# Value products of a windowed attention: which operand stays in the array, and where the division by the sums stands

### Which function is being tuned?

```python
# 16 heads of 64; windows of 32 queries, each sees 64 keys (the window before and its own)
sim  = jnp.einsum('bhwid,bhwjd->bhwij', q, k2) * 8.0      # 32 x 64 for each head and window
attn = jax.nn.softmax(jnp.where(mask, -max, sim), -1)     # exp(...) / sum over the 64 keys
out  = jnp.einsum('bhwij,bhwje->bhwie', attn, v2)         # 32 x 64 for each head and window
x    = out.reshape(b, n, 1024) @ Wo + x                   # Wo is 1024 x 128
```

### What does the change do?

The value products are made with the values as the stationary operand (64 keys x 64 dims) and the turned probabilities as the moving one (64 keys x 32 queries). A product then comes out as 64 dims x 32 queries, which is how `att_t` has it, so the steps O, their two tiles `att` and the semaphores of both are gone; OC copies from `out_ps` itself. Odd head pairs write their two heads to the other half of the partitions, and the rows of Wo are swapped to match on the host. The division (AN) is applied to `probs` in halves, ahead of T, so T waits for it in place of the exponentials. The lists of the steps are put in a new order, and the ring has an empty slot PAD in place of one of the steps.

```diff
 PE_ORDER = """
-S00 S01 PA0 PB0 PA1 BI WO PB1 PA2 CEN PB2 VAR NK PA3 UP0 TK PB3 S10 S11 UP1 UP2 TU T00 T01 KN0 NQ V0 KN1 V1 PV00
-PV01 T10 V2 TQ V3 T11 O00 PV10 PV11 O01 DN O10 O11
+PA0 PB0 S00 PAD S01 PA1 PB1 BI WO PA2 NK CEN PB2 VAR PA3 PB3 TK UP0 S10 S11 UP1 UP2 T00 TU NQ KN0 T01 V0 PV00
+KN1 DN PV01 V1 T10 V2 V3 T11 TQ PV10 PV11
 """
 DVE_ORDER = """
-XS M0 RB0 RA0 RA1 BI XA XB RB1 RA2 RB2 XG CK RA3 RB3 H0 M1 UC TC00 TC01 KM0 H1 H2 CQ KM1 VC1 TC10 AT0 VC3 TC11
-AT1 X
+XS RA0 RB0 M0 RA1 RB1 BI XA XB RA2 CK AN00 RB2 XG RA3 RB3 AN01 H0 M1 TC00 UC H1 H2 KM0 TC01 KM1 X AN10 CQ VC1
+TC10 AN11 VC3 TC11
 """
 ACT_ORDER = """
-E00 E01 QA0 QB0 E02 QA1 SQ QB1 LN QA2 E03 RTK LG G0 QB3 QB2 QA3 G1 G2 LE E10 E11 VC0 E12 E13 VC2 RTQ OC00 OC01
+QA0 QB0 E00 QA1 QB1 E01 E02 SQ QA2 LN E03 RTK LG G0 QB2 QA3 G1 QB3 G2 LE E10 E11 VC0 E12 E13 OC00 VC2 OC01 RTQ
 OC10 OC11
 """
-RING = [s for s in PE_ORDER if s[0] in ("PA", "PB", "TU", "KN", "V", "T", "O", "DN")]
+RING = [s for s in PE_ORDER if s[0] in ("PA", "PB", "TU", "KN", "V", "T", "DN", "PAD")]
...
                 if kind == "OC":
-                    act.wait_ge(o_made, at(g, 2 * TILES, 2 * i + c + 1))
+                    act.wait_ge(pv_ready, at(g, TILES, i + 1))
-                    nc.scalar.activation(att_t[:, 4 * c:4 * c + 4, P * i:P * (i + 1)],
-                                         bank_of(("O", i, c))[:, :].rearrange("p (j c) -> p j c", c=P), ACT.Copy
+                    nc.scalar.activation(att_t[:, :, P * i:P * (i + 1)].rearrange("p (j a) q -> p a j q", a=2)[:, c, :, :],
+                                         out_ps[c][:, :].rearrange("p (j c) -> p j c", c=P), ACT.Copy
...
-                if kind == "AT":
-                    dve.wait_ge(exp_ready, at(g, TILES * PARTS, PARTS * (i + 1)))
-                    V.reciprocal(inv_sums[i][:, :, :].rearrange("p j e -> p (j e)"), sums[i][:, :]
-                    dve.wait_ge(pv_ready, at(g, TILES, i + 1))
-                    for e in range(2):
-                        last = V.tensor_tensor(
-                            att[i][:, :, e, :], out_ps[e][:, :].rearrange("p (j d) -> p j d", d=DIM_HEAD),
-                            inv_sums[i][:, :, e:e + 1].to_broadcast([P, PAIRS, DIM_HEAD]), ALU.mult)
-                    last.then_inc(att_ready, 1)
+                if kind == "AN":
+                    i, c = s[1], s[2]
+                    part = slice(4 * c, 4 * c + 4)
+                    dve.wait_ge(exp_ready, at(g, TILES * PARTS, PARTS * i + 2 * (c + 1)))
+                    V.reciprocal(inv_sums[i][:, part, :].rearrange("p j e -> p (j e)"), sums[i][:, 8 * c:8 * c + 8]
+                    V.tensor_tensor(probs[i][:, part, :, :].rearrange("p j e k -> p (j e) k"),
+                                    probs[i][:, part, :, :].rearrange("p j e k -> p (j e) k"),
+                                    inv_sums[i][:, part, :].rearrange("p j (e o) -> p (j e) o", o=1)
+                                    .to_broadcast([P, PAIRS, KEYS]), ALU.mult).then_inc(scaled, 1)
...
                 if kind == "T":
-                    pe.wait_ge(exp_ready, at(g, TILES * PARTS, PARTS * i + 2 * (c + 1)))
+                    pe.wait_ge(scaled, at(g, 2 * TILES, 2 * i + c + 1))
...
-                if kind == "O":
-                    for j in range(4):
-                        last = pe.transpose(bank_of(s)[:, P * j:P * (j + 1)],
-                                            att[i][:, 4 * c + j, :, :].rearrange("p e k -> p (e k)"), ident[:, :])
...
                 if kind == "PV":
-                    if (i, half) == (1, 0):
-                        pe.wait_ge(att_ready, at(g, TILES, 1))
+                    if (i, c) == (1, 0):
+                        pe.wait_ge(o_copied, at(g, 2 * TILES, 2))
-                    for j in range(PAIRS // 2 * half, PAIRS // 2 * (half + 1)):
-                        for w in range(WPT):
-                            for e in range(2):
-                                last = mm(out_ps[e][WINDOW * w:WINDOW * (w + 1), DIM_HEAD * j:DIM_HEAD * (j + 1)],
-                                          pt[64 * e:64 * e + 64, j, WINDOW * w:WINDOW * (w + 1)],
-                                          v2[64 * e:64 * e + 64, WPT * i + w,
-                                                     DIM_HEAD * j:DIM_HEAD * (j + 1)],
-                                          start=True, stop=True, skip_group_check=True)
+                    for j0 in range(4 * c, 4 * c + 4, 2):
+                        for w in range(WPT):
+                            for j in (j0, j0 + 1):
+                                for e in range(2):
+                                    side, q0 = 64 * (e ^ (j % 2)), P * (j // 2) + WINDOW * w
+                                    last = mm(out_ps[j % 2][side:side + 64, q0:q0 + WINDOW],
+                                              v2[64 * e:64 * e + 64, WPT * i + w, DIM_HEAD * j:DIM_HEAD * (j + 1)],
+                                              pt[64 * e:64 * e + 64, j, WINDOW * w:WINDOW * (w + 1)],
+                                              start=True, stop=True, skip_group_check=True)
```

More of the change, by code:

```diff
@@ L188, in build @@
         pt = sb("pt", [P, PAIRS, P])
-        att = [sb(f"att{i}", [P, PAIRS, 2, DIM_HEAD]) for i in range(TILES)]
         att_t = sb("att_t", [P, PAIRS, TOKENS])
@@ L198, in build @@
         rstd = sb("rstd", [P, TOKENS])
-        xn = sb("xn", [P, TOKENS])
         xg = sb("xg", [P, TOKENS])
@@ L321, in build @@
             sem(n) for n in ("k_moved", "q_moved", "v_moved", "b1_turned", "logs_ready"))
-        s_ready, max_ready, nb_ready, exp_ready, inv_ready, t_made, t_copied, pv_ready, att_ready, o_made, o_copied = (
-            sem(n) for n in ("s_ready", "max_ready", "nb_ready", "exp_ready", "inv_ready", "t_made", "t_copied",
-                             "pv_ready", "att_ready", "o_made", "o_copied"))
+        s_ready, max_ready, nb_ready, exp_ready, inv_ready, t_made, scaled, t_copied, pv_ready, o_copied = (
+            sem(n) for n in ("s_ready", "max_ready", "nb_ready", "exp_ready", "inv_ready", "t_made", "scaled",
+                             "t_copied", "pv_ready", "o_copied"))
         (wo_ready, x1_ready, xs1_ready, cen_ready, xcsq_ready, var_ready, log_ready, rstd_ready,
@@ L368, in user_before @@
         def user_before(seq, s, g, banks):
-            return next(users_before(seq, s, g, banks), (None, None))
+            return next((x for x in users_before(seq, s, g, banks) if x[0] != ("PAD",)), (None, None))
         def walk_first(order, step):
@@ L759, in step @@
                         act.wait_ge(t_made, at(g, 2 * TILES))
-                        act.wait_ge(inv_ready, at(g, TILES))
                     for j in range(2 * part, 2 * part + 2):
@@ L802, in _ @@
             start_with_credit(dve, v_odd_ready, xs_ready, prod_ready, clamped, rkt_ready, kn_ready,
-                              max_ready, nb_ready, inv_ready, t_copied, att_ready, x1_ready, xs1_ready, xg_ready,
+                              max_ready, nb_ready, inv_ready, t_copied, scaled, x1_ready, xs1_ready, xg_ready,
                               hidden_ready, x_ready, *ls, *la, *lx, f_eps, f_inv, f_k2, f_max, f_kmax, f_qfin, f_qtc, f_kg, f_x1,
@@ L1029, in step @@
                                   ).then_inc(t_copied, 1)
-                if kind == "AT":
-                    i = s[1]
-                    dve.wait_ge(exp_ready, at(g, TILES * PARTS, PARTS * (i + 1)))
-                    V.reciprocal(inv_sums[i][:, :, :].rearrange("p j e -> p (j e)"), sums[i][:, :]
-                                 ).then_inc(inv_ready, 1)
-                    dve.wait_ge(inv_ready, at(g, TILES, i + 1))
-                    dve.wait_ge(pv_ready, at(g, TILES, i + 1))
-                    for e in range(2):
-                        last = V.tensor_tensor(
-                            att[i][:, :, e, :], out_ps[e][:, :].rearrange("p (j d) -> p j d", d=DIM_HEAD),
-                            inv_sums[i][:, :, e:e + 1].to_broadcast([P, PAIRS, DIM_HEAD]), ALU.mult)
-                    last.then_inc(att_ready, 1)
+                if kind == "AN":
[3 more added lines that the diff above has]
+                    V.reciprocal(inv_sums[i][:, part, :].rearrange("p j e -> p (j e)"), sums[i][:, 8 * c:8 * c + 8]
+                                 ).then_inc(inv_ready, 1)
+                    dve.wait_ge(inv_ready, at(g, 2 * TILES, 2 * i + c + 1))
+                    V.tensor_tensor(probs[i][:, part, :, :].rearrange("p j e k -> p (j e) k"),
+                                    probs[i][:, part, :, :].rearrange("p j e k -> p (j e) k"),
+                                    inv_sums[i][:, part, :].rearrange("p j (e o) -> p (j e) o", o=1)
+                                    .to_broadcast([P, PAIRS, KEYS]), ALU.mult).then_inc(scaled, 1)
                 if kind == "BI" and b == 0:
@@ L1088, in _ @@
         def _(pe):
-            start_with_credit(pe, v_made, proj_ready, norm_made, norm_turned, rk_turned, kn_made, s_ready, t_made, o_made,
```

(34 more changed lines are left out.)

### Where does the old version spend its time?

How to read it: one execution, slowest core, us unless ns; L and a number is a source line. 1 busy time by engine, 2 the same in 40 slices (tenths; PEclk the granted TensorE clock), 3 DMA queues, 4 the chain that set the end, 5 groups by cost and what they waited for, 6 DMA issues and landing times.

```text
span 3631.4 us, 155395 instructions
## 1 busy us (share of the span) xinstructions
PE 3440.9 (95%) x64764; PEld 2500.4 (69%) x64764; DVE 2676.7 (74%) x5333; ACT 2701.4 (74%) x9033; POOL 1059.2 (29%) x892
## 2 busy tenths in 40 slices
PE   7789999999999999999999999999999999999997
PEld 4457667776776767676677767666766776677775
DVE  5667777777777777777777777777777776777775
ACT  5668787777877777777778777777777786877776
POOL 2223233332323233232323223232323232332321
PEclk9899999999999999999999999999999999999999
DMA  2065655655565555555465655555565655555563
GB/s 69 1 129 112 130 114 123 135 112 123 125 129 108 123 130 117 127 114 125 105 147 112 138 111 118 118 129 118 112 138 107 133 123 124 109 120 120 111 130 76
DMA packets 361283, 421.61 MB, mean 116 GB/s; under 512 B 52291, under 2 KB 265814, under 8 KB 359814
## 3 DMA queue, kind: packets, MB, share of 16 engines
q1 hardware_dynamic: 360582, 411.67, 52.5%
HBM read 19.30 MB, written 2.10 MB: 6 GB/s over the span
## 4 chain that ended last, share of the span: by engine, by line
PE 77%; SPq 8%; issue 4%; DMA 3%; POOL 1%; DVE 1%; ACT 1%; POOLq 0%; DVEq 0%; ACTq 0%
PE ring_ps L1231 19%; PE out_ps L1341 9%; SPq L475 8%; PE ring_ps L1276 7%; PE score_ps L1294 7%; PE out_ps L1370 6%; PE out_ps L1330 6%; PE small_ps L1242 5%; PE ring_ps L1314 4%; PE ring_ps L1305 4%; DMA kt<-ks 3%; PE ring_ps L1377 3%; PE score_ps L1286 2%; POOL qs L606 1%; PE ring_ps L1266 1%
## 5 line engine op out<-in xcount | busy, mean ns | idle before, releaser
L764 ACT ACTIVATE probs<-score_ps,neg_max,rq 128x64 f32<-128x64 f32 x3072 | 1202.5, 426 | 331.2 <-DVE neg_max L1021 329.9
L606 POOL TENSOR_TENSOR ks<-prod 128x1024 f32<-128x1024 f32 x192 | 454.6, 2368 | 2305.3 <-DVE prod L983 2305.3
L983 DVE TENSOR_TENSOR prod<-ring_ps,tables 128x512 f32<-128x512 f32 x1536 | 952.8, 683 | 134.4 <-PE ring_ps L1231 130.1
L1231 PE MATMUL ring_ps<-xs,wqk 128*128 128x256 f32 x3072 | 776.4, 391 | 22.9 <-issue 14.8
L764 ACT ACTIVATION_READ_ACCUMULATOR probs<-score_ps,neg_max,rq 128x1 f32 x3072 | 699.9, 228 | 0.0
L1231 PEld LDWEIGHTS ring_ps<-xs,wqk 128*128 128x128 f32 x3072 | 562.4, 192 | 148.9 <-issue 60.0
L719 ACT ACTIVATE square<-ring_ps,biases 128x512 f32<-128x512 f32 x768 | 503.3, 702 | 39.1 <-DVE prod L983 28.1
L752 ACT ACTIVATE att_t<-ring_ps 128x512 f32<-128x512 f32 x384 | 219.4, 596 | 375.1 <-PE ring_ps L1314 375.0
L606 POOL TENSOR_TENSOR qs<-prod 128x1024 f32<-128x1024 f32 x192 | 452.6, 2357 | 16.7 <-DVE prod L983 12.7
L1016 DVE TENSOR_REDUCE row_max<-score_ps 128x8 f32<-128x512 f32 x384 | 246.5, 684 | 242.5 <-PE score_ps L1294 242.5
L1276 PE MATMUL ring_ps<-wv,xs 128*128 128x512 f32 x768 | 414.8, 622 | 0.6 <-issue 0.5
(11 more groups left out here) (184 smaller groups left out, 4188.2 us busy)
## 6 DMA issues: line engine op xcount, KB each, us to landing
v<-vs SPq DMA_DIRECT2D x1344, 128.0 KB
qt<-qs SPq DMA_DIRECT2D x768, 128.0 KB
kt<-ks SPq DMA_DIRECT2D x768, 128.0 KB
v<-vs SPq DMA_DIRECT2D x192, 64.0 KB
wqk<-in_L_ffn_Wqkv SPq DMA_DIRECT2D x6, 1024.0 KB, 5.2
wv<-in_L_ffn_Wqkv SPq DMA_DIRECT2D x6, 512.0 KB, 4.9
wo<-in_L_ffn_Wo SPq DMA_DIRECT2D x6, 512.0 KB
out_dram<-ks SPq DMA_DIRECT2D x16, 128.0 KB, 1.9
```

What stands on the lines that cost most here:

```text
L606: pool.tensor_tensor(dst, prod_a[p % 2], prod_b[p % 2], ALU.add).then_inc(rot_ready, 1)
L764: last = nc.scalar.activation(probs[i][:, j, e, :], score_ps[e][:, KEYS * j:KEYS * (j + 1)], ACT.Exp, bias=neg_max[:, h:h + 1], scale=rq[p ...
L983: last = V.tensor_tensor((prod_b if a else prod_a)[p % 2][:, f, :] .rearrange("p (u c) -> p u c", u=2), bank[:, :].rearrange("p (u c) -> p ...
L1231: last = mm(bank_of(s)[:, TOKENS * f:TOKENS * (f + 1)], wqk[:, n, 2 * c + f, a, :], xs[:, WINDOW:PADDED], start=True, stop=True)
```

### How long did it take before?

| what | value |
|---|---|
| median of 3 runs (lowest to highest) | 3644.95 us (3630.65 to 3669.45) |
| the profiled execution: its own time / its span | 3633.57 us / 3631.4 us |
| TensorE matmuls busy (PE) | 3440.9 us, 95% of the span |
| TensorE weight loads busy (PEld) | 2500.4 us, 69% |
| VectorE (DVE) | 2676.7 us, 74% |
| ScalarE (ACT) | 2701.4 us, 74% |
| GpSimd (POOL) | 1059.2 us, 29% |
| mean granted clock of TensorE | 0.988 |
| chain that ended last, by engine | PE 77%, DMA queue of SyncE 8%, issue 4%, DMA 3%, DVE 1%, ACT 1% |

### What was predicted before the run?

The prediction took TensorE, busy for 95% of the span, to bound the layers. From 3645 us it took 199 us for the turns and added 48 us for division and gaps: about 3495 us, range 3430 to 3690 us.

### Faster or slower?

New time over old: 0.9629, so faster.

| | before | with the change |
|---|---|---|
| median (lowest to highest) | 3639.78 us (3630.65 to 3669.45) | 3509.77 us (3505.84 to 3513.74) |
| the profiled execution: its own time / its span | 3633.57 / 3631.4 us | 3505.84 / 3503.7 us |
| TensorE matmuls busy | 3440.9 us, 95% | 3347.6 us, 96% |
| VectorE busy | 2676.7 us, 74% | 2776.1 us, 79% |
| ScalarE busy | 2701.4 us, 74% | 2697.6 us, 77% |

The ratio of the times is 0.9629, with a 95% interval of 0.9572 to 0.9687: faster, by 130 us of the medians.

The account below looks back on a forecast made before the run.

Parts of the forecast that it names:

- The sum of 3495 us: Whole kernel: 3645 us less 199 us for the turns plus 48 us for division and gaps, about 3495 us.
- TensorE bounds the kernel, so its time comes off the end: TensorE, busy 95%: removing sixteen turns, 2.07 us a period, takes 199 us off the end over 96 periods.
- Wider loads are mostly hidden: Value products on TensorE: instruction supply limits them, so 64-column loads leave them at about 3.2 us a period.
- The rival: Value products: loads set the pace, doubled columns cost 6.32 us a period, 3750 us; slower by over 1% had 0.21.
- If the load and the stream of one part of the array follow each other: Value products, in-between case: about 0.9 us more for each tile gives back nearly all, near 3620 us; no own chance.
- 0.5 us a period, 48 us, for the division ahead of the turns and new gaps: Allowance against the gain: division between exponentials and turns of the probabilities, plus gaps of the new order, 48 us.
- VectorE keeps its load: VectorE, busy 74%: load stays, since the division touches as many elements on the probabilities as on the products.

### Why the prediction held in its sum and failed in one of its steps

The main cause of the gain is that sixteen turns of the products in each of 96 periods left TensorE, the engine that sets the pace. In the kernel before they took 2.07 us a period, 199 us in all. With sixteen like them put back into the changed kernel (182 us of its chain) the time rose by 162 us, from 3510 to 3672 us. Against it stand dearer value products. The sum of 3495 us came within 15 us of the measured 3510 us, and in part by luck: the turns were worth 162 us and not 199, the products cost up to 57 us and not nothing, and some 50 us of gain that the sum does not have made up for it.

- *TensorE bounds the kernel, so its time comes off the end: 199 us for the turns.* Right in the mechanism: 89% of the time put back, 162 of 182 us, reached the end. But it holds less and less: TensorE's share of the chain fell from 77% to 57%. When the products were made 124 us cheaper still, by loading half the columns, only 57 us came off, while waits of the scores for the transfer of keys rose from 13.7 to 61.7 us.
- *Wider loads are mostly hidden, and the products keep about 3.2 us a period.* This step failed. They took 4.13 us in the period read, which makes 93 us in all, and 108 us by their busy time. The prediction took the supply of instructions for the limit, because the scores took 1.41 us behind long matmuls and 1.74 us behind short ones. That may limit loads of 32 columns. It does not limit those of 64: with half the columns loaded and nothing else changed the products fell from 419.2 to 295.0 us, and with twice the columns streamed they stayed at 426.8 us. The load of one had a mean of 105 ns for 32 columns, 135 ns for 64 and, for the projections, 191 ns for 128, 0.9 ns for a column (the turns, which load 128 columns too, had 141 ns). The Trainium skill, "TensorE: Matmul & The Clock Gate", section "LDWEIGHTS (loading the stationary operand)", puts a load at the number of columns over 1.2 ns, whatever the rows; by that rule 32 more columns are an estimated 27 ns, and this case's trace agrees with 30 ns for the difference. For the whole of a load of 32 columns the rule would give the same 27 ns, where the trace has 105 ns, and the trace decides.
- *If loads set the pace, the products cost twice, 6.32 us, and the kernel is slower, 3750 us.* The rival had the mechanism right and the size wrong: the column count doubled, but a load grew only from 105 to 135 ns, 29%, and the products from 3.16 to 4.13 us, 31%. Put against the turns saved, 0.97 us is less than half of 2.07 us.
- *If the load and the stream of one part of the array follow each other, 3620 us.* With 64 columns streamed in place of 32, and 64 loaded, the kernel took 3502 us, no more than with 32: this is ruled out.
- *0.5 us a period, 48 us, for the division ahead of the turns and new gaps.* Near enough for the part that was measured: with the turns of the probabilities no longer waiting for the division the kernel took 3482 us, so it costs 28 to 36 us. The gaps of the new order were not measured by themselves, but TensorE idles less than before, 156.1 us in place of 190.5 us.
- *VectorE keeps its load, as the division touches as many elements.* The load rose from 2676.7 to 2776.1 us, and the count of elements hid what mattered. The old division read its products from PSUM, the new one has both operands in SBUF, and this kind is held up by GpSimd. With the steps in nearly the old order, the divisions falling into GpSimd's additions, one took 2.12 or 2.83 us and not 0.69, and the kernel 4221 us. Moving two of the four divisions of a period, in that same order, almost clear of GpSimd's additions gave 3792 us, with 0.75 us for one in the mean. The Trainium skill, "SBUF — State Buffer", section "Who interferes with whom", says that a VectorE instruction with two SBUF inputs takes a read interface that GpSimd's reads also need, and that whichever comes second waits for the whole instruction; the trace agrees, the two long divisions ending 0.55 and 0.54 us after GpSimd's additions of 2.36 and 2.35 us. In the changed kernel's own order no division is held up: all 384 took 691 to 696 ns. But another step with both operands in SBUF is, the scaling of the row maxima (`neg_max`), which took 627 ns in the mean against 308 ns before. That is 61 us more of VectorE; twice as many reciprocals are 27 us more and the divisions 18 us.

So the order was not the side matter that the prediction made of it. In both versions of the old order that were tried, at 4221 and 3792 us, the change makes the kernel slower than the 3640 us before; other places for the divisions in the old order were not tried. The terms do not add up to the whole: 162 us for the turns, less 57 us for the products and 28 us for the division, leave 77 us of the 130 us measured. The other 53 us stay open. TensorE idles for 34 us less than before, which is most of them by size; that this comes from the new order, or from fewer hand-overs between the products and the output matmul, is argued and not shown, as the new order was never run without the change of operands.

### What carries over to other kernels?

Swapping the operands of a small product so that its result comes out turned saves the turns, but look at the columns of the new stationary operand: where small products are packed, the load can be the price, and the stream may be free. When a step moves from a PSUM source to SBUF sources, count its operands in SBUF and look at what GpSimd does at that moment: here the places of two divisions were worth 429 us, against 130 us for the whole change. Price the next bound too: here a further 124 us off TensorE were worth 57 us.

### What did the runs show of the hardware that was not expected?

- A VectorE multiplication with both operands in SBUF, 0.69 us alone, took 2.12 and 2.83 us when it began inside a 2.36 us addition of GpSimd, and ended 0.55 and 0.54 us after it, so it did little or none of its work before. A VectorE step reading PSUM, inside the same addition, took its usual 0.41 us.
- A short step pays as much. In the changed kernel the scaling of the row maxima, 0.18 us alone, took 0.88 us and ended at 2019.07 us, just behind the addition of GpSimd, at 2019.03 us. Over the kernel its median rose from 178 to 658 ns. What that costs in time was not measured.

```profile
2016.67 2.36 POOL L604 TENSOR_TENSOR qs<-prod 128x1024 f32<-128x1024 f32 x1
...
2018.19 0.88 DVE L1018 SCALAR_TENSOR_TENSOR neg_max<-row_max,rq 128x16 f32<-128x16 f32 x1
```

- For packed float32 products with loads of 64 columns, streaming 64 columns in place of 32 cost 7.6 us over 24,576 of them; loading 32 columns in place of 64 gave 124 us.
- A stall cost more than itself. With the old lists of steps, at 4221 us, TensorE stood idle for 3.23 us up to 2560.89 us, and its granted clock over the stretches around and behind that was (us from the start, us, busy time of each engine, then the granted clock, then DMA):

```profile
2557.70:2560.80 3.10, 0.00 (x0) 0.00 (x0) 3.10 (x3) 2.01 (x4) 2.20 (x1) 1.00 0.00 0
2560.80:2562.60 1.80, 1.71 (x5) 0.76 (x6) 1.41 (x4) 0.00 (x0) 0.00 (x0) 0.61 0.72 142
2563.00:2566.00 3.00, 3.00 (x26) 2.01 (x26) 2.13 (x4) 2.97 (x10) 0.00 (x0) 0.73 0.96 202
2566.00:2572.00 6.00, 6.00 (x146) 3.65 (x143) 5.13 (x11) 5.25 (x27) 0.00 (x0) 1.00 0.33 65
```

It fell to 0.61 and 0.73 of 2.4 GHz, so for part of each stretch the lower level of 1.2 GHz was granted, and was back at 1.00 from 2566 us on.
